# Attention in one core: the row maxima of heads 0 to 7 and 8 to 15 handled separately

**Trace summary.** One profiled execution on the slowest core, in us unless ns is written; L12 is line 12 of the kernel. 1 busy time (PEld: TensorE's weight loads), 2 busy tenths in 40 slices (PEclk: granted clock), 3 DMA queues, 4 the chain that ended last, 5 costly groups with the idle time before them and its releaser, 6 DMA issues. The chain is left out here.

```text
span 2242.4 us, 37424 instructions
## 1 busy us (share of the span) xinstructions
PE 1792.5 (80%) x11083; PEld 1111.3 (50%) x11083; DVE 1468.0 (65%) x2893; ACT 1255.3 (56%) x2126; POOL 716.5 (32%) x924
## 2 busy tenths in 40 slices
PE   5799999999999996455249999984888888878777
PEld 4566666666666664222137777782333333333322
DVE  3455555555555553566437777732999999999878
ACT  2355545555455554322137777713767767767778
POOL 0122212222122212377617775003333333333212
PEclk8799999999999998566579999996899999999989
DMA  6222222222222220122253333380000000000001
GB/s 211 60 61 64 67 64 68 59 65 67 65 67 59 66 65 17 42 72 72 59 109 98 96 94 92 95 248 0 1 1 1 1 0 1 1 1 1 0 29 47
DMA packets 162370, 128.13 MB, mean 57 GB/s; under 512 B 31472, under 2 KB 154416, under 8 KB 161584
## 3 DMA queue, kind: packets, MB, share of 16 engines
q1 hardware_dynamic: 142240, 101.82, 18.0%
q0 software_dynamic: 9216, 19.02, 2.6%
q10 hardware_dynamic: 10832, 6.49, 1.1%
HBM read 39.96 MB, written 36.96 MB: 34 GB/s over the span
## 5 line engine op out<-in xcount | busy, mean ns | idle before, releaser
L559 POOL TENSOR_SCALAR_AFFINE_SELECT prob<-prob 128x512 f32<-128x512 f32 x256 | 164.5, 642 | 706.5 <-ACT prob L507 706.5
L507 ACT ACTIVATE prob<-psT 128x768 f32<-128x768 f32 x256 | 207.6, 811 | 271.9 <-PE psT L348 271.8
L1972 DVE TENSOR_TENSOR_SCAN K_s<-A_s,psD_s 128x514 f32<-128x514 f32 x262 | 318.9, 1217 | 27.0 <-ACT A_s L1820 25.1
L600 DVE TENSOR_REDUCE mx<-psS 128x2 f32<-128x512 f32 x256 | 176.7, 690 | 242.0 <-PE psS L333 242.0
L1700 PE MATMUL psY_s<-M_s,diag 128*128 128x512 f32 x520 | 267.4, 596 | 0.0
L331 PE MATMUL psS<-lat,Q 128*128 128x256 f32 x512 | 197.0, 385 | 40.1 <-DVE mx L602 33.7
L1686 PE MATMUL psC_s<-Ch,sel_s 128*128 128x512 f32 x262 | 147.6, 564 | 92.8 <-DVE M_s L1980 88.1
L1215 POOL DMA_INDIRECT rows_out<-yr_b,slot_b x160 | 161.8, 1011 | 107.0 <-DVE yr_b L1353 56.5
L1686 PEld LDWEIGHTS psC_s<-Ch,sel_s 128*128 128x128 f32 x262 | 49.6, 189 | 270.1 <-DVE M_s L1980 266.3
L1820 ACT ACTIVATE A_s<-dtx,negA 128x512 f32<-128x512 f32 x264 | 180.9, 711 | 0.2
L1980 DVE TENSOR_TENSOR M_s<-K_s,psC_s 128x512 f32<-128x512 f32 x261 | 172.4, 660 | 0.0
(11 more groups left out here) (351 smaller groups left out, 4423.9 us busy)
## 6 DMA issues: line engine op xcount, KB each, us to landing
Q<-Qh SPq DMA_DIRECT2D x512, 64.0 KB, 2.1
Q<-Ql SPq DMA_DIRECT2D x256, 64.0 KB, 2.1
rows_b<-rows_in SPq DMA_DIRECT2D x60, 260.0 KB, 2.8
routed<-rows_out SPq DMA_DIRECT2D x16, 512.0 KB, 5.2
rows_in<-tails SPq DMA_DIRECT2D x16, 260.0 KB, 7.8
rows_in<-HT_m SPq DMA_DIRECT2D x16, 256.0 KB, 2.9
plain_out<-yr_b SPq DMA_DIRECT2D x16, 256.0 KB, 2.3
plain<-plain_out ACTq DMA_DIRECT2D x16, 256.0 KB, 5.4
```

Of the source, the lines that this page charges most:

```text
L507: nc.scalar.activation(prob[:, p % 4, :], psT[:, 0:768], ACT.Exp).then_inc(exp_done, 1)
L559: nc.gpsimd.affine_select(out=near, in_=near, compare_op=ALU.is_ge, fill=zero, base=0, pattern=[[0, 2], [0, 2], [1, P]], channel_multiplier=-1
L600: nc.vector.tensor_reduce(mx[:, 1, 2 * p:2 * p + 2], psS[:, :].rearrange("p (h q) -> p h q", h=2)[:, :, 0:SEQ], AX, ALU.max)
L1972: nc.vector.tensor_tensor_scan(K[:, k % 4, :, :].rearrange("p s t -> p (s t)"), A[:, k % ADEEP, :, :].rearrange("p s t -> p (s t)"), steps ...
```

**Old kernel.**

- median of 3 runs: 2247.46 us (2247.28 to 2247.85)
- profiled execution: 2244.14 us, span 2242.4 us
- TensorE (PE) busy: 1792.5 us, 80% of the span
- VectorE (DVE) busy: 1468.0 us, 65%
- ScalarE (ACT) busy: 1255.3 us, 56%
- GpSimd (POOL) busy: 716.5 us, 32%

**Computes.**

```python
q = jnp.einsum('bld,dhk->blhk', x, Wq)             # 16 heads
latent = jnp.einsum('bld,dc->blc', x, Wkv_down)    # 32 wide
k = jnp.einsum('blc,chk->blhk', latent, Wk_up)
v = jnp.einsum('blc,chk->blhk', latent, Wv_up)
attn = jnp.einsum('bqhd,bkhd->bhqk', q, k) / jnp.sqrt(HD)
attn = jax.nn.softmax(jnp.where(causal, attn, neg_inf), axis=-1)
y = jnp.einsum('bqhd,hdo->bqo', jnp.einsum('bhqk,bkhd->bqhd', attn, v), Wout)
x = x + ga * y
```

**Change tried.** The maxima of heads 0 to 7 and those of heads 8 to 15 get tiles, semaphores and transfers of their own. The first half of sequence n + 1 is split behind pair 3, turned and copied at pair 5 of step n, and read back at its end. The second half is split behind pair 7, turned and copied at pair 0 of the next step and read back at pair 2. Each of the eight passes of a step has one score pass of the next sequence; before, pass 3 held two and pass 7 none. On VectorE `query_lo` now comes before the maximum of pair 4, and `context(n, 1)` before that of pair 5.

```diff
@@ -193,8 +193,9 @@
         Ql = sb("Ql", [P, 2, 2, SEQ], F32R)
         Q = sb("Q", [P, 2, HEADS, SEQ], F32R)
         mx = sb("mx", [P, 2, HEADS])
-        mhl = sb("mhl", [P, 2, 2, HEADS])
-        nm = sb("nm", [2 * HEADS, SEQ], F32R)
+        HALF = HEADS // 2
+        mhl = sb("mhl", [P, 2, 2, 2, HALF])
+        nm = [sb(f"nm{i}", [2 * HALF, SEQ], F32R) for i in range(2)]
         prob = sb("prob", [P, 4, 768])
         lden = sb("lden", [P, SEQ])
         rden = sb("rden", [P, SEQ])
@@ -257,14 +258,11 @@
          q_done, q_hi, q_lo, s_done, max_done, mh_done, mhl_done, mt_done, nm_done, st_done, exp_done, causal_done, pv_done,
          lden_done, rden_done, ctx_done, y_done, x_done) = [ctx.enter_context(nc.semaphore("a_" + n)) for n in names]
         q_moved = [ctx.enter_context(nc.semaphore(f"a_q_moved{i}")) for i in range(2)]
-        nm_moved = ctx.enter_context(nc.semaphore("a_nm_moved"))
+        nm_moved = [ctx.enter_context(nc.semaphore(f"a_nm_moved{i}")) for i in range(2)]
         Q_MOVE, NM_MOVE = 12 * 16, 16
-        nm_out = ctx.enter_context(nc.semaphore("a_nm_out"))
-        S.spent = range(S.spent_from, nm_out.num + 1)
-        nm_dram = nc.dram_tensor("nm_dram", [2, HEADS, SEQ], F32, kind="Internal").ap()
-
-        BESIDE = ((0,), (1,), (2,), (3, 4), (5,), (6,), (7,), ())
-
+        nm_out = [ctx.enter_context(nc.semaphore(f"a_nm_out{i}")) for i in range(2)]
+        S.spent = range(S.spent_from, nm_out[1].num + 1)
+        nm_dram = nc.dram_tensor("nm_dram", [2, 2, HALF, SEQ], F32, kind="Internal").ap()
 
         EXP0, PV0, CTX0, X0 = 1, 2, 1, 1
         mod = S.mod[0]
@@ -286,7 +284,7 @@
                 def latent(n, par, first=False):
                     pe.wait_ge(h_done, n + 1)
                     if not first:
-                        pe.wait_ge(nm_done, n)
+                        pe.wait_ge(nm_done, n * 2 - 1)
                     nc.tensor.matmul(psM[0:3 * LD, 0:SEQ], wlat[:].rearrange("p r c -> p (r c)"), H[:, par, :],
                                      start=True, stop=True).then_inc(lat_done, 1)
 
@@ -339,8 +337,8 @@
                     last.then_inc(s_done, 1)
 
                 def scores_t(n, par, p):
-                    if p == 0:
-                        pe.wait_ge(nm_moved, n * NM_MOVE + NM_MOVE)
+                    if p % 4 == 0:
+                        pe.wait_ge(nm_moved[p // 4], n * NM_MOVE + NM_MOVE)
                     pe.wait_ge(exp_done, n * PAIRS + (p + EXP0))
                     heads = Q[:, par, 2 * p:2 * p + 2, :]
                     nc.tensor.matmul(psT[:, 0:512].rearrange("p (f k q) -> p k f q", f=2, k=2), lat[:, par, 1, 0:P],
@@ -376,11 +374,11 @@
                     if g == GROUPS - 1:
                         last.then_inc(y_done, 1)
 
-                def max_t(n):
-                    pe.wait_ge(mhl_done, n + 1)
+                def max_t(n, half):
+                    pe.wait_ge(mhl_done, n * 2 + half + 1)
                     for qb in range(2):
-                        last = nc.tensor.transpose(psM[0:2 * HEADS, qb * P:(qb + 1) * P],
-                                                   mhl[:, qb, :, :].rearrange("p a h -> p (a h)"), S.ident[:])
+                        last = nc.tensor.transpose(psM[0:2 * HALF, qb * P:(qb + 1) * P],
+                                                   mhl[:, half, qb, :, :].rearrange("p a h -> p (a h)"), S.ident[:])
                     last.then_inc(mt_done, 1)
 
                 pe.wait_ge(S.loaded_x[0], 16)
@@ -397,34 +395,41 @@
                     scores(0, 0, p, first=True)
                     if p == 0:
                         latent(1, 1, first=True)
+                    if p == 5:
+                        pe.wait_ge(lat_lo, 2)
+                        max_t(0, 0)
                     if p in (1, 2):
                         query(1, 1, p - 1)
                     if p == 2:
                         latent_tokens(1, 1)
-                max_t(0)
                 pe.wait_ge(nm_done, 1)
                 mean(2)
                 def step(n, par, left=2):
 
 
                     for p in range(PAIRS):
-                        if p < 4 and left:
+                        if left:
                             scores(n + 1, 1 - par, p)
                         scores_t(n, par, p)
+                        if p == 0:
+                            if left == 2:
+                                pe.wait_ge(xc_done, n + 3)
+                            max_t(n, 1)
                         if p == 1 and left == 2:
+                            pe.wait_ge(nm_done, n * 2 + 2)
                             var(n + 2)
                         if p == 3 and left == 2:
                             query(n + 2, par, 0)
                         if p == 5:
                             project(n, 0)
+                            if left:
+                                if left == 2:
+                                    pe.wait_ge(lnv_done, n + 3)
+                                max_t(n + 1, 0)
                         if p >= 2 and p % 2 == 0:
                             values(n, par, p // 2 - 1)
-                        if 3 <= p < 7 and left:
-                            scores(n + 1, 1 - par, p + 1)
                     if left == 2:
                         query(n + 2, par, 1)
-                    if left:
-                        max_t(n + 1)
                     project(n, 1)
                     if left == 2:
                         latent(n + 2, par)
@@ -489,16 +494,18 @@
                         act.wait_ge(q_moved[half], t * Q_MOVE)
                     nc.scalar.copy(Qh[:, half, :, :], psQ[:, :].rearrange("p (h q) -> p h q", h=2)).then_inc(q_hi, 1)
 
-                def max_copy(n):
-                    act.wait_ge(mt_done, n + 1)
-                    nc.scalar.copy(nm[:], psM[0:2 * HEADS, 0:SEQ]).then_inc(nm_done, 1)
-                    act.wait_ge(nm_done, n + 1)
-                    act.dma_start(nm_dram.rearrange("a h q -> (a h) q"), nm[:].bitcast(F32)).then_inc(nm_out, 16)
-
-                def max_move(t, par):
-
-                    act.wait_ge(nm_out, t * 16 + 16)
-                    act.dma_start(Q[3 * LD:3 * LD + 2, par, :, :].bitcast(F32), nm_dram).then_inc(nm_moved, 16)
+                def max_copy(n, half):
+                    act.wait_ge(mt_done, n * 2 + half + 1)
+                    nc.scalar.copy(nm[half][:], psM[0:2 * HALF, 0:SEQ]).then_inc(nm_done, 1)
+                    act.wait_ge(nm_done, n * 2 + half + 1)
+                    act.dma_start(nm_dram[half].rearrange("a h q -> (a h) q"), nm[half][:].bitcast(F32)
+                                  ).then_inc(nm_out[half], 16)
+
+                def max_move(t, par, half):
+
+                    act.wait_ge(nm_out[half], t * 16 + 16)
+                    act.dma_start(Q[3 * LD:3 * LD + 2, par, half * HALF:(half + 1) * HALF, :].bitcast(F32), nm_dram[half]
+                                  ).then_inc(nm_moved[half], 16)
 
                 def softmax_exp(n, p):
                     act.wait_ge(st_done, n * PAIRS + (p + 1))
@@ -519,8 +526,8 @@
                     latent_hi(n, n)
                     for half in range(2):
                         query_hi(n, half, first=(n == 0))
-                max_copy(0)
-                max_move(0, 0)
+                max_copy(0, 0)
+                max_move(0, 0, 0)
 
                 nc.scalar.copy(S.spare[:, 4:5], S.eps[:, 0:1]).then_inc(exp_done, EXP0)
                 def step(n, par, left=2):
@@ -530,26 +537,31 @@
                         if p == 1 and left == 2:
                             square(n + 2)
                         softmax_exp(n, p)
+                        if p == 0:
+                            max_copy(n, 1)
                         if p == 1 and left == 2:
                             inv_std(n + 2)
+                        if p == 2:
+                            max_move(n, par, 1)
                         if p == 3 and left == 2:
                             query_hi(n + 2, 0)
+                        if p == 5 and left:
+                            max_copy(n + 1, 0)
                     if left:
-                        max_copy(n + 1)
+                        max_move(n + 1, 1 - par, 0)
                     if left == 2:
 
                         query_hi(n + 2, 1)
                         latent_hi(n + 2, par)
                     inv_den(n, GROUPS - 1)
-                    if left:
-                        max_move(n + 1, 1 - par)
 
                 with nc.scalar.Fori(0, NSEQ // 2 - 1) as j:
                     for par in range(2):
                         step(j * 2 + par, par)
                 step(NSEQ - 2, 0, left=1)
                 step(NSEQ - 1, 1, left=0)
-                act.wait_ge(nm_moved, NSEQ * NM_MOVE)
+                for half in range(2):
+                    act.wait_ge(nm_moved[half], NSEQ * NM_MOVE)
 
             @block.gpsimd
             def _(pool):
@@ -603,12 +615,13 @@
```

(31 more changed lines are left out.)

**Predicted.** TensorE's order was taken to bound each attention step; 0.55 + 0.23 - 1.0 = -0.22 us, times 31 steps, gave -7 us and so 2240.5 us, range 2231 to 2252.

**After the run.** Change in run time: +0.16%.

The changed kernel takes 2251.12 us (median of 16 runs, 2247.94 to 2253.56) against 2247.85 us (16 runs, 2246.15 to 2250.04): ratio 1.0016, 95% interval 1.0008 to 1.0023. It is 3.3 us slower.

The account below looks back on a forecast made before the run.

Parts of the forecast that it names:

- the sum of the step times: Attention's steps: two losses, 0.55 and 0.23 us, less 1.0 us gained, give -0.22 us a step, -7 us over 31.
- End of the step, 1.0 us back: At a step's end, TensorE no longer waits for split maxima and their copy before the last value products: 1.0 us gained.
- Scores of pair 1 later by 0.55 us: At pair 0, the second half's transposes wait for the centring, so the next scores start 0.55 us later.
- Scores of pair 6 later by 0.23 us: At pair 5, the context product goes ahead of the maximum that scores wait for: 0.23 us lost, hiding the other transposes.
- Transfers of the maxima waited for nowhere: In attention, the maxima's transfers leave earlier and should hold up nothing; before, they cost 0.15 us a step, mostly hidden.
- the way to a slower kernel: ScalarE's second copy and transfer issue delay normalization and third maximum 0.4 us a step, gain only 0.8: about 2259 us.

Follow-up runs that it names:

- two kernels whose VectorE code of the later stages lies alike: The changed kernel with sixteen fills on VectorE, 2231.92 us, and the kernel before with twenty-six such fills, 2242.26 us.
- the other three experiments: Changed kernel plus sixteen VectorE fills, 2231.92 us; kernel before plus twenty-six VectorE fills, 2242.26 us; kernel before plus seventeen ScalarE copies, 2246.43 us.
- the four experiments: Kernel before plus ten VectorE fills, 2257.19 us; plus twenty-six, 2242.26 us; plus seventeen ScalarE copies, 2246.43 us; changed kernel plus sixteen VectorE fills, 2231.92 us.

**Why the prediction was wrong.**

The prediction was 2240.5 us, 7 us faster; the kernel took 2251.12 us, 3.3 us slower than the kernel before. The main cause lies outside attention. The change puts 10 more instructions into VectorE's program ahead of the state-space loop; at each jump back of that loop VectorE then waits 3.4 to 3.9 us and not some 1.9 us, and the stage takes 557.1 and not 544.4 us. With ten idle instructions on VectorE (fills of one column of an unused tile, in the last attention step) and nothing else, the kernel before became 12.5 us slower (2257.19 against 2244.70 us, stage 555.3 us); with sixteen such fills the changed kernel took 2231.92 us (stage 540.1 us). Seventeen more instructions on ScalarE left the stage at 544.0 us. So the place of VectorE's code sets the stage's time.

The step that failed is the sum of the step times, "0.55 + 0.23 - 1.0 = -0.22 us, times 31 steps -7 us": it takes all that lies outside the steps of attention as unchanged. The signs that it passed over: the diff changes the number of VectorE's instructions ahead of later loops of that engine, and VectorE already idled at this loop's jump before the change (1.49 and 0.43 us ahead of its first two scans). Within attention the sum was mis-sized too: it put a later third maximum and the earlier start of the first sequence at nothing (both below). The predicted range, 2231 to 2252 us, holds the measured time by luck: nothing that it was worked out from lies outside attention.

Point by point within a step (pairs and score passes are counted from 0):

- End of the step, 1.0 us back: right. From the last query product to the last value products 1.87 us and before 2.82 us, 0.95 us back.
- Scores of pair 1 later by 0.55 us, since the second half's transposes wait for the centring: right. From the last output projection of a step to these scores it is 3.16 us (403.11 to 406.27) and was 2.62 us (410.67 to 413.29): 0.54 us.
- Scores of pair 6 later by 0.23 us, with the other transposes hidden: right. From pass 5 to pass 6 it is 2.41 us (416.68 to 419.09) and was 2.19 us (398.21 to 400.40): 0.22 us.
- Transfers of the maxima waited for nowhere: right. TensorE's list of waits in attention names them no more; before, over some 28 steps, it held 4.7 us at the weight loads and 3.8 us at the products of the same passes, which overlap.
- Left out of the sum, and in part why a step gained so little: pass 3 comes 0.16 us later after pass 2 (3.19 and 3.03 us), since VectorE takes the maximum that this pass waits for behind the normalization, which comes later. It was named as the way to a slower kernel, at 0.4 us.

So a step gains 0.04 us and not 0.22: centrings follow each other at 25.25 and 25.53 us in turn, before at 25.30 and 25.57 us. The 31 steps bring some 1.4 us and not 7. What the prediction did not see within attention is larger: the first sequence's maxima leave 7.9 us earlier (72.90 and 65.03 us), and the first exponential starts at 74.4 and not at 81.4 us. From there to the last residual it is another 3.6 us less (806.1 and 809.7 us), of which the steps account for the smaller part; in the last step before, TensorE waited 1.11 us for the maxima, and now it does not. Attention as a whole gained 10.6 us in the trace, and 10.3 us between two kernels whose VectorE code of the later stages lies alike (2231.92 and 2242.26 us). So attention became faster, as forecast, but not by the steps that were to bring it, and the state-space stage took it back: 12.5 us less 10.3 us is 2.2 us, of the 3.3 us measured.

Left open: between attention's end and the first expert block the profiled execution took 5.4 us longer than before (270.4 and 265.0 us). Of these, 1.5 us lie in the routing loop (207.1 and 205.6 us from the last residual of attention to the loop's end); it took 207.3 us with ten fills on VectorE and 205.5 to 206.0 us in the other three experiments, so this part too goes with the place of VectorE's code. Another 2.7 us lie between VectorE's first instruction of the block plan and its first one behind that plan, where it idles while SyncE's transfers pad `rows_in` (27.9 and 25.3 us; 25.7 to 26.7 in the four experiments), whose cause stays open. The medians leave room for 1 us of all this. That the wait at the jump is one for code is inferred: the profile does not assign the instruction queue's packets to an engine, but in this stage they kept their places within 0.3 us when ScalarE's code was moved and changed them when VectorE's was. That the wait follows the place of VectorE's code was shown by moving that code alone.

**What to carry to other kernels.**

A change that adds instructions moves the code behind it, on each engine by its own count: before a time is forecast or a result is put down to the change, compare the stages that the diff does not touch, and look at the first instruction after each loop's jump back. If one of them got slower, move the code by a few idle instructions on that engine alone, and judge the change between kernels whose code lies alike. The releaser that a profile names need not be what held the engine: the decays named here had been done for 2.27 us. In such a case look at the instruction queue.

**What the runs showed of the hardware.**

- Ten or sixteen instructions of 128 x 1 in an idle place moved the time of a 2.2 ms kernel by +12.5 us, and the changed kernel from a ratio of 1.0016 to one of 0.9948, some 15 us. At the jump, packets of the instruction queue came 2.4 to 2.5 us apart after the change (1644.54, 1646.94, 1649.47 us), and the scan that waited began at 1649.01 us, 2.1 us behind the second. The Trainium skill, "Runtime: NRT & Kernel Launch", section "Instruction fetch mechanics", says that a taken branch to code outside the engine's small window has to fetch it before it goes on. The waits of 1.3 to 3.9 us at the jumps agree. It gives the blocks as 16 KiB; three packets moved 0.02 MB here, some 8 KB each.
- TensorE's clock fell behind the long wait. The windows of 4 us after the change show it (PE busy, weight loads, VectorE, ScalarE, GpSimd, granted clock, transfers):

```profile
1648.00:1652.00 4.00, 1.13 (x3) 0.48 (x3) 2.99 (x4) 3.95 (x6) 2.70 (x3) 0.98 0.01 2
1652.00:1656.00 4.00, 3.88 (x7) 1.76 (x7) 4.00 (x6) 1.78 (x3) 0.00 (x0) 0.59 0.00 0
1656.00:1660.00 4.00, 4.00 (x13) 2.03 (x11) 4.00 (x6) 2.60 (x5) 0.00 (x0) 1.00 0.00 0
```

  After an idle time of 3.48 us (to 1650.87) TensorE's granted clock was 0.59 of full speed over 4 us, most of that time at its lower level (1.2 GHz). Before the change the longest idle time at this jump was 1.39 us, and the clock was 1.00 in the windows from 1648 to 1660 us. VectorE was busy throughout the slow 4 us, so the lower clock can have cost little; the stage's loss exceeds that of VectorE's waits by 0.7 us, for all other causes together.
